# LoRA factors gathered in 32 pieces to their partitions, and the last quarter's convolution ahead of its units

### Which function is being tuned?

```python
# layer 0
u_m = u * mask[:, None, :]
y = irfft(rfft(u_m, n=2*L) * rfft(kernel, n=2*L))[..., :L] + u_m * D[:, None]
y = y * mask[:, None, :]
high = norm(y, axis=-1) > 64.0
y_l = einsum('bsi,oi->bso', y, dequant(qweight, lut4, 4))
y_h = einsum('bsi,oi->bso', y, dequant(qweight, lut8, 8))
x = x + where(high[..., None], y_h, y_l) + bias
# layer 1: cond, then ffn on its result
output = einsum('bsd,od->bso', X, W) + b
A = lora_A[lora_ids]; Bm = lora_B[lora_ids]        # 64 x 1024 x 16 tables
X1 = output + einsum('bsr,bwr->bsw', einsum('bwr,bsw->bsr', A, X), Bm) * 2.0
H = einsum('btd,do->bto', X1, W2.T) + b2
z = einsum('btd,dr->btr', X1, A2)
# routing weights of 8 experts from H and z, softmax, top 2 -> p_mix
out = x + H + einsum('btr,ro->bto', z * p_mix, Bmat) * 0.5
```

### What does the change do?

Four things are changed. (1) Each of the 32 sequences' LoRA-B factors is gathered by an indirect DMA of its own, 128 rows of 128 values, straight to the partitions where the matmul needs them; the store to `lb_sel` and the reload are gone. ScalarE reorders each chunk of 8 sequences when it lands, and TensorE multiplies blocks 0 and 1 chunk by chunk. (2) The LoRA-A gathers come after all LoRA-B chunks, into four stages instead of two; ScalarE's expansion of the 8-bit codes waits for their stores; the stores of the turned weights and of the blocks go from GpSimd's queue to SyncE's. (3) `codes_for` asks for the part tables (`lp`) between the two halves of the codes instead of after both. (4) In the last quarter the convolution runs after units 0 to 3, and norm, ranking and scatter run while units 5 to 11 are still going; in the other quarters the wait for `tok_out` moves to unit 11.

```diff
-        la_stage = [w2b[:, 2048:3072], act0[:, 0, TC:TC + L]]
+        la_stage = [w2b[:, 2048:3072], act0[:, 0, TC:TC + L], lb_stage[2], lb_stage[3]]
...
@@ SyncE
-            for c in range(NCH):
-                sp.dma_start(ids[:, 0, c:c + 1], bass.AP(a["itok_B_14_62"].tensor, BC * c, [[1, BC], [0, 16], [1, 1]])
-                             ).then_inc(who_in, 16)
+            sp.dma_start(ids[:, 0:B], a["itok_B_14_62"].partition_broadcast(P)).then_inc(who_in, 16)
...
             w2_block(2)
             w2_block(3)
+            turned_stored(0)
+            turned_stored(1)
             sp.dma_start(frow, a["feature_rows"].partition_broadcast(P)).then_inc(len_in, 16)
             w2_block(4)
+            turned_stored(2)
+            block_stored(0)
+            sp.dma_start(bg_rows.rearrange("(c p) e -> p c e", p=P), bg_stage).then_inc(bg_out, 16)
+            block_stored(1)
             w2_block(5)
+            turned_stored(3)
+            block_stored(2)
+            w2_block(6)
+            turned_stored(4)
             sp.wait_ge(act_lo, 8)
             sp.dma_start(code_lo.rearrange("(o p) i -> p o i", p=P), codes_lo).then_inc(lo_stored, 16)
-            w2_block(6)
+            block_stored(3)
             w2_block(7)
+            turned_stored(5)
...
                 for half in range(2):
+                    if half:
+                        sp.wait_ge(parts_stored, 16)
+                        sp.wait_ge(lb_done, q * 4 + 4)
+                        sp.sem_inc(held, 1)
+                        sp.dma_start(lp, lp_src[bass.ds(q, 1)]).then_inc(lp_in, 16)
                     sp.wait_ge(oh_done, q * 4 + 2 * half + 2)
...
-                sp.wait_ge(parts_stored, 16)
-                sp.wait_ge(lb_done, q * 4 + 4)
-                sp.sem_inc(held, 1)
-                sp.dma_start(lp, lp_src[bass.ds(q, 1)]).then_inc(lp_in, 16)
 
             rows_for(0)
+            block_stored(4)
+            turned_stored(6)
             codes_for(0)
+            block_stored(5)
+            turned_stored(7)
+            block_stored(6)
             toeplitz_for(0, 0)
...
@@ GpSimd
-            for c in range(NCH):
-                chosen(lb_stage[c], "L1_cond_lora_B", 0, c, lb_got)
-            pl.wait_ge(lb_got, 64)
-            for c in range(NCH):
-                pl.dma_start(lb_sel[P * c:P * c + P, :], lb_stage[c]).then_inc(lb_put, 16)
-            pl.wait_ge(lb_put, 64)
-            for c in range(NCH):
-                factor_loaded(c)
+            b_factors = a["L1_cond_lora_B"].rearrange("n (p k) r -> (n p) (k r)", k=KC)
+            for n in range(B):
+                pl.indirect_dma_start(lb_stage[n // BC][:, P * (n % BC):P * (n % BC) + P], None, b_factors,
+                                      bass.IndirectOffsetOnAxis(who[:, n:n + 1], 0)).then_inc(lb_in[n // BC], 16)
...
+            pl.wait_ge(who_ready, 2)
+            a_factors = a["L1_cond_lora_A"].rearrange("n (j m) r -> (n j) (m r)", j=16)
+            pl.wait_ge(lbn_ready, NCH)
+            for c in range(NCH):
+                pl.indirect_dma_start(la_stage[c], None, a_factors,
+                                      bass.IndirectOffsetOnAxis(who[:, B + c:B + c + 1], 0)).then_inc(la_got, 16)
+            pl.wait_ge(la_got, 64)
...
@@ ScalarE
-            ac.wait_ge(lbn_in, 64)
-            for c in range(NCH):
+            def factor(c):
+
+                ac.wait_ge(lb_in[c], 16 * BC)
                 ac.activation(lbn[c].rearrange("p k (b r) -> p b k r", b=BC),
                               lb_stage[c].rearrange("p (b k r) -> p b k r", b=BC, k=KC), ACT.Copy).then_inc(lbn_ready, 1)
+
+            factor(0)
...
+            block(4)
+            turned(6)
+            ac.wait_ge(la_put, 128)
...
             def quad(q, last):
-                for u in range(9):
+                for u in range(12):
+                    if u == (4 if last else 9):
+                        ac.wait_ge(ys_done, q + 2)
+                        ac.wait_ge(bp_out, 64)
+                        ac.activation(junk, ys, ACT.Square, accum_out=ssq[:, bass.ds(q, 1)]).then_inc(sq_done, 1)
                     take(q, u)
...
@@ TensorE
-            pe.wait_ge(lbn_ready, 4)
-            for n in range(6):
+            for c in range(NCH - 1):
+                for n in range(2):
+                    block(n, (c,), False)
+            block(0, (NCH - 1,))
+            turned(2)
+            block(1, (NCH - 1,))
+            turned(3)
+            for n in range(2, 6):
                 block(n)
                 turned(n + 2)
...
+            first_of_all = {0: ((1, 0), (1, 1), (1, 2)), 1: ((1, 3), (1, 4), (1, 5)), 2: ((1, 6), (1, 7), (0, 0)),
+                            3: ((0, 1), (0, 2), (0, 3))}
...
-                    unit(q, u, (lambda: rank(q - 1)) if u == 2 and not first else None)
+                    unit(q, u, (lambda: rank(q - 1)) if u == 2 and not first else (
+                        lambda: rank(q)) if u == 8 and last else None)
...
-                    for bank, j in after.get(u, ()):
+                    for bank, j in (first_of_all if last else after).get(u, ()):
                         mm = convolve(bank, j, par)
-                    if u == 8:
+                    if u == (3 if last else 8):
                         mm.then_inc(conv_done, 1)
...
@@ VectorE
-            ve.wait_ge(who_in, 64)
-            ve.tensor_scalar(who[:, 0], ids[:, 0], 16.0, cc(C_LOW), ALU.mult, ALU.add).then_inc(who_ready, 1)
+            ve.wait_ge(who_in, 16)
+            ve.tensor_scalar(who[:, 0:B], ids[:, 0:B], float(P), cc(C_PART), ALU.mult, ALU.add).then_inc(who_ready, 1)
...
-                    if u == 9:
+                    if u == (5 if last else 9):
...
                         if not first:
                             ve.wait_ge(scattered, q * 16)
-                            ve.wait_ge(tok_out, q * 16)
...
+                    if u == 8 and last:
+                        ve.wait_ge(tok_out, q * 16)
+                        place(q)
...
+                    if u == 11 and not first and not last:
+                        ve.wait_ge(tok_out, q * 16)
+                    if u == 6 and last:
+                        chosen(q)
                 level(2, u)
                 level(3, u)
-                ve.wait_ge(sq_done, q + 2)
-                ve.tensor_scalar(low[:, 0:1], ssq[:, bass.ds(q, 1)], EST_T * EST_T, None, ALU.is_le
-                                 ).then_inc(low_done, 1)
+                if not last:
+                    chosen(q)
...
-            place(NQ - 1)
```

More of the change, by code:

```diff
@@ L56 @@
 NS = NT + 1
-C_ID, C_LORA, C_R32, C_R1, C_PHI, C_NPHI, C_LOW, C_OWN, C_PHI4, C_NPHI4, C_FAC, C_BELOW = (
-    0, 128, 640, 672, 704, 705, 706, 707, 715, 716, 717, 718)
+C_ID, C_LORA, C_R32, C_R1, C_PHI, C_NPHI, C_LOW, C_OWN, C_PHI4, C_NPHI4, C_FAC, C_PART, C_BELOW = (
+    0, 128, 640, 672, 704, 705, 706, 707, 715, 716, 717, 718, 719)
 C_T = C_BELOW + 128
@@ L80, in shape_constants @@
     c[:, C_NPHI4] = c[:, C_NPHI] + 0.25
+    c[:, C_PART] = p
     c[:, C_FAC] = 2 * (p // BC % KC) + p // 64
@@ L101, in build_kernel @@
     tok_at = nc.dram_tensor("tok_at", (T, 1), I32).ap()
-    lb_sel = nc.dram_tensor("lb_sel", (NCH * P, L), F32).ap()
     la_sel = nc.dram_tensor("la_sel", (NCH * P, L), F32).ap()
@@ L126, in build_kernel @@
         bias = sb("bias", [P, KC], F32)
-        ids = sb("ids", [P, 2, NCH], I32)
-        who = sb("who", [P, 2, NCH], I32)
+        ids = sb("ids", [P, B + NCH], I32)
+        who = sb("who", [P, B + NCH], I32)
         tok = sb("tok", [P, 1], I32)
@@ L271, in build_kernel @@
         who_in = sem("who_in"); who_a_in = sem("who_a_in"); who_ready = sem("who_ready")
-        lb_got = sem("lb_got"); lb_put = sem("lb_put")
-        lbn_in = sem("lbn_in"); lbn_ready = sem("lbn_ready")
-        la_got = [sem("la_got%d" % c) for c in range(2)]; la_put = [sem("la_put%d" % c) for c in range(2)]
+        lb_in = [sem("lb_in%d" % c) for c in range(NCH)]
+        lbn_ready = sem("lbn_ready")
+        la_got = sem("la_got"); la_put = sem("la_put")
         w2_in = [sem("w2_in0"), sem("w2_in1")]; w2_full = sem("w2_full"); w2_free = sem("w2_free")
@@ L277, in build_kernel @@
         bw_full = sem("bw_full"); bw_ready = sem("bw_ready"); bw_out = [sem("bw_out0"), sem("bw_out1")]
-        bw_late = sem("bw_late"); bg_out = sem("bg_out"); bp_ready = sem("bp_ready"); bp_out = sem("bp_out")
+        bg_out = sem("bg_out"); bp_ready = sem("bp_ready"); bp_out = sem("bp_out")
         k_stored = sem("k_stored"); lo_stored = sem("lo_stored"); parts_stored = sem("parts_stored")
@@ L347, in _ @@
             for c in range(NCH):
-                sp.dma_start(ids[:, 1, c:c + 1], bass.AP(a["itok_B_14_62"].tensor, BC * c, [[0, 16], [1, BC], [1, 1]])
+                sp.dma_start(ids[:, B + c:B + c + 1], bass.AP(a["itok_B_14_62"].tensor, BC * c, [[0, 16], [1, BC], [1, 1]])
                              ).then_inc(who_a_in, 16)
@@ L358, in _, with turned_stored, block_stored @@
```

(88 more changed lines are left out.)

### What does the profiler show before the change?

How to read it: one execution, slowest core, us unless ns; L and a number is a source line. 1 busy time by engine, 2 the same in 40 slices (tenths; PEclk the granted TensorE clock), 3 DMA queues, 4 the chain that set the end, 5 groups by cost and what they waited for, 6 DMA issues and landing times.

```text
span 1194.8 us, 24806 instructions
## 1 busy us (share of the span) xinstructions
PE 1057.1 (88%) x9057; PEld 760.1 (64%) x9057; DVE 595.5 (50%) x1313; ACT 263.5 (22%) x689; POOL 315.5 (26%) x276
## 2 busy tenths in 40 slices
PE   2199989998888899989399999999999979999998
PEld 2198755655555555656288888865555667677776
DVE  3595378877887878888553233320010114432221
ACT  3297412221131222212420101001111231000000
POOL 3462335544454545553100000010100000100000
PEclk9999989999999999999599999999989979999999
DMA  6989675555565544541644644366212200332311
GB/s 185 297 171 256 180 210 158 150 156 148 163 182 148 183 153 146 162 144 40 77 136 159 206 153 153 123 189 222 71 38 69 84 26 1 108 130 97 97 61 53
DMA packets 107434, 163.80 MB, mean 137 GB/s; under 512 B 45632, under 2 KB 74832, under 8 KB 107248
## 3 DMA queue, kind: packets, MB, share of 16 engines
q1 hardware_dynamic: 89872, 112.10, 31.7%
q0 software_dynamic: 14624, 50.43, 14.4%
q10 hardware_dynamic: 2880, 0.43, 0.2%
HBM read 123.59 MB, written 39.34 MB: 136 GB/s over the span
## 4 chain that ended last, share of the span: by engine, by line
PE 72%; DMA 11%; issue 6%; SPq 4%; DVE 4%; ACT 2%; POOL 1%; DVEq 0%; ACTq 0%; POOLq 0%
PE ps L1197 15%; PE ps L1087 15%; PE ps L993 12%; PE ps L1127 9%; PE ps L1017 9%; PE ps L923 3%; DMA w<-lut_parts 3%; PE ps L1207 2%; SPq L399 2%; DVE ps L1449 2%; DMA act<-code_lo 1%; PE ps L1066 1%; DMA w<-lb_sel 1%; PE ps L1102 1%; PE ps L1132 1%
## 5 line engine op out<-in xcount | busy, mean ns | idle before, releaser
L993 PEld LDWEIGHTS ps<-ruv,act 128*128 128x128 bf16 x3072 | 187.1, 100 | 140.9 <-ACT w L781 93.9
L993 PE MATMUL ps<-ruv,act 128*128 128x136 bf16 x3072 | 217.4, 226 | 47.1 <-ACT w L781 40.0
L1449 DVE COPY_PREDICATED ps<-w,ps 128x384 f32<-128x384 uint8 (+7 forms) x768 | 213.6, 324 | 76.9 <-PE ps L993 60.1
L1197 PE MATMUL ps<-hi_lo,w_low 128*128 128x512 f32 x768 | 181.6, 396 | 0.0
L612 POOL TENSOR_TENSOR ruv<-w,cst 128x408 bf16<-128x408 bf16 x128 | 124.5, 996 | 213.7 <-PE ps L993 108.3
L1197 PEld LDWEIGHTS ps<-hi_lo,w_low 128*128 128x128 f32 x768 | 144.7, 190 | 39.9 <-issue 10.2
L1087 PE MATMUL ps<-wq_hi,xs_hl 128*128 (+1 forms) x544 | 151.9, 396 | 1.6 <-DVE xs_hl L1499 1.6
L781 ACT ACTIVATE w<-ps 128x48 f32 (+3 forms) x384 | 59.5, 206 | 336.1 <-DVE ps L1449 330.1
L1127 PE MATMUL ps<-w 128*128 128x512 f32 x256 | 117.8, 610 | 0.0
L1087 PEld LDWEIGHTS ps<-wq_hi,xs_hl 128*128 128x128 f32 x544 | 102.2, 190 | 22.7 <-issue 2.0
L1476 DVE TENSOR_SCALAR act<-act,cst 128x2048 bf16<-128x2048 uint8 x62 | 94.4, 1523 | 0.1
(11 more groups left out here) (247 smaller groups left out, 1110.9 us busy)
## 6 DMA issues: line engine op xcount, KB each, us to landing
act<-code_lo SPq DMA_DIRECT2D x128, 128.0 KB
ruv<-k_pad SPq DMA_DIRECT2D x32, 512.0 KB, 6.5
act<-k_pad SPq DMA_DIRECT2D x32, 512.0 KB, 6.6
ruv<-x_sorted SPq DMA_DIRECT2D x17, 512.0 KB, 6.2
x_slots<-ruv SPq DMA_DIRECT2D x17, 512.0 KB, 3.2
w<-in_x SPq DMA_DIRECT2D x64, 128.0 KB, 3.5
w<-in_L_ffn_W SPq DMA_DIRECT2D x8, 512.0 KB, 7.6
w<-w2t_rows SPq DMA_DIRECT2D x8, 512.0 KB, 4.3
```

The lines of the kernel that those rows point to most:

```text
L993: mm = pe.matmul(ps[:, 2 + 2 * j + g, at:at + A17 * 8], oh[pr % 2][:, g, k * P:k * P + P], lb[pr % 2][:, g, part].rearrange("p o a -> p (o ...
L1197: mm = pe.matmul(ps[:, bank + half, :], xt[:, i % 4, x, k], m[:, k, TC * half:TC * half + TC], start=(k == 0 and x == 0 and m is m_hi), st ...
L1449: ve.copy_predicated(rows[:, :, :, 0:w], m.unsqueeze(3).broadcast_to([P, 2, 8 * (end - first), w]), rows[:, :, :, w:2 * w]).then_inc(mux[s ...
```

### What were the times without the change?

| what | value |
| --- | --- |
| time, median of 3 runs | 1189.94 us (1182.98 to 1192.9) |
| profiled execution | 1196.64 us |
| its span | 1194.8 us |
| granted TensorE clock, mean | 0.968 of full speed |
| PE busy | 1057.1 us (88%) |
| DVE busy | 595.5 us (50%) |
| ACT busy | 263.5 us (22%) |
| POOL busy | 315.5 us (26%) |
| one-hot matmuls (L993) | 217.4 us in 3072 |
| convolution matmuls (L1017) | 78.4 + 79.2 us in 1536 |
| predicated copies (L1449) | 213.6 us in 768 |

### What was expected?

Until about 141 us, PE was taken to work through eight weight blocks waiting for gathered factors. Gains of 9 (front), 5 (loop) and 4 us (end) sum to 18 off 1190, giving 1172 us, range 1158 to 1193.

### Did it help?

Faster: a run takes 0.65% less time than it did.

| | before | after |
| --- | --- | --- |
| time, median of 20 runs each | 1187.33 us (1181.1 to 1192.9) | 1180.37 us (1173.02 to 1188.21) |
| ratio, 95% interval | | 0.9935 (0.9912 to 0.9957) |
| profiled execution, its span | 1196.64 us, 1194.8 us | 1182.56 us, 1181.0 us |
| input transposes of quarter 0 begin | 139.27 us | 163.82 us |
| input transposes of quarter 15 begin | 545.02 us | 534.80 us |

The change takes 0.65% off, about 7 us. The two profiled executions differ by 14 us, because the one of before lies 9 us above its median and the one of after 2 us. The start of the loop moved 25 us later, the loop itself became 35 us shorter in these two executions, and the rest changed by a few us.

The account below looks back on a forecast made before the run.

Parts of the forecast that it names:

- Front, the gathers: Before the loop: 32 gathers at 1.24 us take 40 us; about 6 us each of blocks 0 and 1 leave the path.
- Front, the LoRA-A gathers: Before the loop: these gathers move later and ScalarE's code expansion waits for their stores, which returns 3 us.
- Loop: In the quarters: PE waits for Pool only 6.4 us; asking for part tables sooner removes most of that, minus 5 us.
- End: Last quarter: some 8 us of norm, ranking and scatter move under the units, which take about 4 us longer; net minus 4.
- The way to the other side: Front: 32 gathers at about 2.4 us fill the queue, last chunk near 90 us, time about 1202 us; slower by over 1%: 0.1.

### Why was the prediction right in direction and range, and wrong in every term?

The forecast was 1172 us (1158 to 1193), with 0.6 for faster by over 1%. The time is 1180.37 us, 0.65% faster: inside the range, but in the class that had 0.3. The sum of three gains (9 in the front, 5 in the loop, 4 at the end) was 18 us; the measured gain is 7 us, and none of the three terms has the forecast size. That the time lies inside the range is luck: the front came out some 30 us worse than forecast, the loop 15 to 24 us better.

The main cause of the outcome: asking for the part tables sooner gains 20 to 29 us in the loop, and the new front loses 20 to 22 us of it, because its LoRA-A stores land late and ScalarE stands 41.9 us waiting for them. With the tables sooner alone, the kernel took 1163.2 us beside 1183.59 us for the kernel before; with the new front alone it took 1204.15 us beside the same. From the traces: the loop from the first input transposes to the last is 395 to 406 us in four kernels with late tables (mean 399.8) and 369 to 374 us in four with early ones (mean 371.2), minus 28.6 us; the loop begins at 140.5 us on average in four kernels with the old front and at 162.3 us in two with the new one, plus 21.9 us; the last quarter gives 0.7 us. The sum, minus 7.4 us, agrees with the measured 7 us, but it rests on one trace of each kernel, and the kernels of a group differ in other parts too.

The measured times of the parts do not add up as well: 20.4 us less for the tables, 20.6 us more for the front, and 6.2 us more for the last quarter with the moved wait make 6 us more than before, where the whole change is 7 us less. Each part has an interval of about 4 us to either side, which hardly covers these 13 to 14 us. On top of the new front, the tables and the last quarter together took off some 28 us; why more than the tables alone with the old front stays open.

- **Front, the gathers: 32 at 1.24 us each, so that block 2 of the eight weight blocks starts near 65 instead of 76.8 us.** Nearly right: 12 us were forecast and 9 came. The gathers took 1.5 us each on average, and block 2 began at 67.7 us. The prediction tied the price of a gather to whether the queue is empty; the trace does not bear that out, since the last 15 of the 32, issued back to back, took 0.94 to 0.95 us each, while VectorE stood idle. The nine that took 1.5 to 2.5 us all fell before that, into VectorE's busy time, as did four quick ones; the reason is not tested. With the LoRA-A stores written in long rows, which takes their cost away (its LoRA-A term is then not the reference's), the loop begins at 126.7 us, 14 us sooner than with the old front, and the kernel took 1144.41 us.
- **Front, the LoRA-A gathers: they move later, and this returns 3 us.** This is the term that failed. The prediction names the new wait of ScalarE and puts 3 us on it without a working; it did not ask when the stores land. The eight stores write 64-byte pieces; they took 60 us, from 78.22 to 137.94, and GpSimd itself issued nothing for 21.3 and 17.0 us between them. In the kernel before the same pieces drained in the background from 55 us on, and ScalarE did not wait for them. Against the same stores in long rows they cost about 36 us of loop start (162.3 against 126.7), not 3.
- That ScalarE's wait is itself the larger part of the 21.9 us by which the loop starts later is shown by the kernel in which the LoRA-A factors go through two buffers in two rounds: the same pieces, ending 11 us later, but no wait of ScalarE. There the loop begins 12.3 us sooner than in the changed kernel, and the time is 1170.32 us, 0.9881 of the kernel before. GpSimd's own wait for the same stores is next in line.
- **Loop: TensorE waits for GpSimd only 6.4 us, so 5 us are to be gained.** The step that failed is reading a row of waits as the whole cost. The first unit of a quarter needs GpSimd's first two tables, and at 13 of 15 borders between quarters it starts 0.24 to 0.25 us after the second. The pauses at these borders, up to 3.3 us long, are 21 us in all; 14.6 us of them were booked to ScalarE, which happened to finish a copy last that the unit did not need. They are part of the 40.0 us under "waits for ScalarE", of which 25.4 us remain after the change. Four of the longer pauses were also followed by matmuls at a lower granted clock (0.50 to 0.64 in the 4 us behind). Of the 33 us between the loops before and after, 23 are idle time and 10 are shorter busy time for about the same matmuls.
- **End: the last quarter 4 us longer, some 8 us saved behind it, net 4 us.** Not confirmed. The lengthening was as estimated (27.2 instead of 23.0 us from its first unit to its last). The saving behind it was not seen: the scatter of the sorted rows, issued 3 us ahead of the broadcast of the bias row, took 7.7 to 9.9 us in the five kernels with the new order instead of 3.6 us in the three with the old, and in four of the five VectorE waited 2.2 to 3.5 us for the scatter of the quarter before. The last quarter's edits without the other parts measured 1.0028 (0.9994 to 1.0061) of the kernel before.
- **The way to the other side: gathers of about 2.4 us each fill the queue, and the time is 1202 us.** It did not happen; the danger was in what stood behind the gathers in the same queue.

Left open: why the last quarter's edits together with the moved wait for `tok_out` (the end of the scatter of row indices) came out slower alone (1.0065, 1.003 to 1.0101). One interval between quarters in a loop with late tables is anything from 24.5 to 31 us, and the four such loops differ by 11 us, so a single trace of each does not show it.

### What carries over to other kernels?

When a change adds a wait for a store, size it by when the store lands, and look at the size of its pieces: moving slow stores later is free only as long as nobody waits for them. When a wait is put down to one engine, check in the code which count of its semaphore is needed; if that was reached earlier, the wait belongs to another partner, and a start that follows that partner's work by the same distance every time (here 0.24 us) tells which. A gain in one stage and a loss in another can cancel, so measure the parts alone before the sum is kept, and do not count on their adding up: here the tables alone are worth 1.8%, the whole change 0.65%.

### What did the runs show of the hardware that was not expected?

Eight 256 KB stores from GpSimd in 64-byte pieces took 60 us, and GpSimd issued nothing for 38 us of them; in 4 KB rows all eight were issued in 5 us. Indirect gathers of 128 rows of 512 B cost 1.24 us each at best, 1.5 us on average over 32; the slow ones all fell into VectorE's busy time. The scatter of the last quarter, 512 KB, took 3.6 us in the three kernels that issue the bias broadcast ahead of it and 7.7 to 9.9 us in the five that issue it 3 us behind; no run changed this order alone.
